# A two-batch attention and mixture-of-experts layer: one range flag per batch, a third pair of score banks, projections in strips of 32

**Profile.** One profiled execution on the slowest core, in us unless ns is written; L12 is line 12 of the kernel. 1 busy time (PEld: TensorE's weight loads), 2 busy tenths in 40 slices (PEclk: granted clock), 3 DMA queues, 4 the chain that ended last, 5 costly groups with the idle time before them and its releaser, 6 DMA issues.

```text
span 345.7 us, 13410 instructions
## 1 busy us (share of the span) xinstructions
PE 327.1 (95%) x5363; PEld 166.9 (48%) x5363; DVE 236.4 (68%) x655; ACT 297.4 (86%) x530; POOL 205.2 (59%) x271
## 2 busy tenths in 40 slices
PE   5888999999997999999999999999999999999995
PEld 5557423322322455555555555455555555543233
DVE  7998767686086835995389836994379835992383
ACT  1867798899896998999899998999989998999980
POOL 8446901777781476767667674477636675671920
PEclk9999999999999999999999999999999999999999
DMA  6495999741284555638465643646335634133702
GB/s 173 86 272 134 266 185 240 222 125 53 78 223 86 108 160 118 185 99 194 115 164 152 151 130 95 147 143 172 99 109 139 178 91 134 46 83 105 216 2 61
DMA packets 71594, 47.86 MB, mean 138 GB/s; under 512 B 31238, under 2 KB 65350, under 8 KB 71515
## 3 DMA queue, kind: packets, MB, share of 16 engines
q1 hardware_dynamic: 68347, 41.65, 48.1%
q0 software_dynamic: 2272, 4.69, 4.1%
q10 hardware_dynamic: 912, 0.66, 0.9%
HBM read 35.19 MB, written 11.98 MB: 136 GB/s over the span
## 4 chain that ended last, share of the span: by engine, by line
PE 57%; POOL 10%; DVE 9%; ACT 7%; SPq 6%; DMA 6%; issue 5%; ACTq 0%; POOLq 0%
PE ps L1429 20%; PE ps L1345 20%; PE ps L1373 10%; POOL xslot_dram L652 9%; ACT probs L811 5%; PE ps L1386 5%; DMA xslot_dram<-free_rows 4%; DVE ps L986 3%; DVE xn_row L874 2%; SPq L405 2%; ACT probs L815 1%; SPq L459 1%; PE ps L1407 1%; DMA xslot_dram<-xn_row,slot 1%; DVE st L852 1%
## 5 line engine op out<-in xcount | busy, mean ns | idle before, releaser
L811 ACT ACTIVATE probs<-ps 128x512 f32<-128x512 f32 x384 | 201.1, 611 | 20.3 <-DVE ps L986 15.1
L1429 PE MATMUL ps<-q_aug,k_aug 128*32 128x512 bf16 x2048 | 159.2, 381 | 5.4 <-ACT probs L815 0.8
L1345 PE MATMUL ps<-probs,v_aug 128*32 128x512 f32 x1024 | 131.9, 592 | 0.7 <-ACT probs L811 0.7
L1429 PEld LDWEIGHTS ps<-q_aug,k_aug 128*32 128x32 bf16 x2048 | 50.4, 95 | 120.0 <-ACT probs L811 79.7
L986 DVE SCALAR_TENSOR_TENSOR ps<-ps,ndelta,toep 128x256 f32<-128x256 f32 (+2 forms) x160 | 74.3, 514 | 38.4 <-PE ps L1429 37.2
L986 DVE SCALAR_TENSOR_TENSOR ps<-ps,toep 128x384 f32<-128x384 f32 (+2 forms) x160 | 64.6, 452 | 20.2 <-PE ps L1429 19.3
L815 ACT ACTIVATE probs<-ps 128x1024 f32<-128x1024 f32 x64 | 63.2, 1028 | 6.9 <-PE ps L1429 6.7
L684 POOL TENSOR_TENSOR gated<-gv_sb 128x256 f32<-128x256 f32 x39 | 28.4, 729 | 53.4 <-DVE gv_sb L1122 52.9
L658 POOL DMA_INDIRECT y_dram<-ytok,meta x39 | 39.1, 1004 | 15.1 <-DVE ytok L1133 9.6
L652 POOL DMA_INDIRECT xslot_dram<-xn_row,slot x32 | 31.2, 975 | 25.1 <-DMA xslot_dram<-free_rows 15.0
L1373 PE MATMUL ps<-room,w_ring 128*32 128x128 f32 x1248 | 40.9, 273 | 1.8 <-DVE room L1113 1.8
(11 more groups left out here) (143 smaller groups left out, 223.4 us busy)
## 6 DMA issues: line engine op xcount, KB each, us to landing
w_ring<-in_w_t SPq DMA_DIRECT2D x39, 256.0 KB, 3.5
w_ring<-in_w_t SPq DMA_DIRECT2D x39, 128.0 KB, 3.2
q_aug<-parts_dram SPq DMA_DIRECT2D x144, 32.0 KB
k_aug<-parts_dram SPq DMA_DIRECT2D x48, 96.0 KB
toep<-ext_dram SPq DMA_DIRECT2D x4, 768.0 KB, 11.7
parts_dram<-room SPq DMA_DIRECT2D x8, 384.0 KB, 3.9
xslot_dram<-free_rows SPq DMA_DIRECT2D x4, 650.0 KB, 12.5
room<-xslot_dram SPq DMA_DIRECT2D x36, 64.0 KB
```

The source lines that it names most:

```text
L811: act.activation(p[:, j2 * CHUNK:(j2 + 1) * CHUNK], ps[:, 2 * (h % 2) + j2, :], ACT.Exp, scale=QSCALE).then_inc(probs_ready, 1)
L1345: last = mm(ps[32 * h:32 * h + VROW, PV_BANKS[c], :], v_aug[:, b * BLOCKS + j, at:at + VROW], probs[:, (g % 2) * HG + h, j2 * CHUNK:(j2 + ...
L1429: last = mm(ps[strip:strip + 32, 2 * (h % 2) + j2, :], k_aug[:, h, j * P + strip:j * P + strip + 32], q_aug[:, h, c * CHUNK:(c + 1) * CHUN ...
```

**Timings so far.**

| quantity | value |
|---|---|
| time, median of 3 (lowest, highest) | 348.38 us (347.66, 348.88) |
| time of the profiled execution | 347.52 us |
| its span | 345.7 us |
| PE busy | 327.1 us, 95% |
| ACT busy | 297.4 us, 86% |
| DVE busy | 236.4 us, 68% |
| POOL (GpSimd) busy | 205.2 us, 59% |
| TensorE clock granted | 1.0 throughout |

**Reference program.**

```python
def attn(x, W_qkv, b_qkv, W_out, b_out, rel_bias):          # x: (2, 1024, 128)
    q, k, v = split(x @ W_qkv + b_qkv)                       # 16 heads of 8
    scores = einsum('bihd,bjhd->bhij', q, k) / sqrt(8)
    scores = scores + rel_bias[clip(i - j + 128, 0, 256)]    # per head
    return softmax(scores) @ v  ->  reshape @ W_out + b_out
def moe(x, Wg, W1, b1, W2, b2, W3, b3):                      # 8 experts, hidden 256
    topv, topi = top_k(x @ Wg.T, 2); w = softmax(topv)
    h = silu(x @ W1[e].T + b1[e]) * (x @ W2[e].T + b2[e])
    return sum over the two experts of w * (h @ W3[e].T + b3[e])
out = x + attn(layernorm(x)) + moe(layernorm(x))
```

**Modification.** The flag before the first step now covers batch 0 alone. The maxima of batch 1's queries and keys are taken by DVE in steps 1 to 3, its flag is computed around steps 10 to 12, and PE, DVE, GpSimd and the sync engine read it there and branch on it ahead of step 32, where batch 1's general path would stand. In the prologue the value projection of batch 0, its eviction, the exponential of the normalisation (with its table load) and small bias work stand before the transposes of batch 1; the value bias of batch 0 goes ahead of the last parts of chunks 2 and 3 on GpSimd; the loads of the first query and key operands stand ahead of the stores of chunk 1, and the store of chunk 2 ahead of the loads of the second halves. The expert tiles lie one step later, 17 to 57. In steps 7 to 10, 12 to 16 and 60 to 63 the scores rotate through three pairs of banks instead of two. Value projection, output projection and the tile biases are issued as four 32-row strips instead of one 128-row matmul. The expert results of chunks 2 and 3 are loaded and added before those of 0 and 1, and the projection of chunk 2 uses another bank.

The diff, cut to its core (the general path's functions, moved into one function per engine with the batch as argument, are left out):

```diff
-TILE_STEPS = [s for s in range(16, 57) if s not in (37, 45)]
+TILE_STEPS = [s for s in range(17, 58) if s not in (37, 45)]
...
+Y_ORDER = [*range(NCH - HALVES, NCH), *range(NCH - HALVES)]
...
+BOUND_STEPS = {1: [(2, 0)], 2: [(2, 1)], 3: [(3, 0), (3, 1)]}
+FLAG_STEP = GROUPS + PAIRS - 1
...
+WIDE_STEPS = [7, 8, 9, 10, 12, 13, 14, 15, 16, 60, 61, 62, 63]
...
+def score_pairs():
+
+    pairs, last, used = [], [None] * 3, []
+    for n in range(ITERS * GROUPS * HG):
+        free = range(3) if n // HG in WIDE_STEPS else range(2)
+        pair = min(free, key=lambda p: -1 if last[p] is None else last[p])
+        pairs.append(pair)
+        used.append(last[pair])
+        last[pair] = n
+    return pairs, used, last[2]
+
+
+PAIR_BANKS = 0, 2, 5
+PAIR_OF, USED_BY, LAST_WIDE = score_pairs()
+
+
+def score_bank(it, g, h):
+
+    return PAIR_BANKS[PAIR_OF[(it * GROUPS + g) * HG + h]]
...
-        qk_r = probs[:, 0:2, :].rearrange("p n (s t) -> p n s t", s=2)
+        qk_r = toep[:].rearrange("p h t -> p (h t)")[:, 2 * HG * NEAR:2 * HG * NEAR + 4 * CHUNK].rearrange(
+            "p (n s t) -> p n s t", n=2, s=2)
...
-        SUM_BANK, WARM_BANKS, LOGIT_BANKS = 4, (3, 7), (7, 5)
-        RANK_BANK, V_BANKS = 5, (5, 6)
-        PROJ_BANKS = 6, 6, 6, 5, 6
+        SUM_BANKS, SUM_COL, WARM_BANKS, LOGIT_BANKS = (2, 6), (0, 2 * P), (3, 4), (7, 5)
+        RANK_BANK, V_BANKS = 5, (2, 3, 5, 6)
+        PROJ_BANKS = 6, 6, 4, 5, 6
...
+                    load_q(b * NHG, half, [gen_reloaded[b]] * HALVES)
+
             store_parts(0)
             sp.wait_ge(far_ready, 2 * PARTS)
             sp.dma_start(far_dram, far).then_inc(far_stored, 16)
-            store_parts(1)
-
             sp.wait_ge(parts_stored[0], 32)
             sp.wait_ge(shift_stored, 16)
             load_q(0, 0)
             sp.wait_ge(far_stored, 16)
             load_k(0, 0)
+            store_parts(1)
+            store_parts(2)
             sp.wait_ge(parts_stored[1], 32)
             load_k(0, 1)
             load_q(0, 1)
-            store_parts(2)
             store_parts(3)
...
             sp.wait_ge(flag_ready, 1)
             fast = sp.value_load(fast_i[0:1, 0:1], min_val=0, max_val=1)
             with sp.If(fast < 1):
...
+                load_general(0)
...
             for s in range(ITERS * GROUPS):
+                if s == NHG * GROUPS:
+
+                    with sp.If(fast_late < 1):
+                        load_general(1)
                 step(s // GROUPS, s % GROUPS)
+                if s == FLAG_STEP + 2:
+
+                    sp.wait_ge(flag_ready, BATCH)
+                    fast_late = sp.value_load(fast_i[0:1, 1:2], min_val=0, max_val=1)
...
-                    for n in range(NCH):
+                    for n in Y_ORDER:
...
+            split_rest(0)
+            pool.wait_ge(b3_ready, 1)
+            pool.tensor_tensor(b3_r[:], b123_sb[:, GV:BIASES], b3_p[:, 0, :], ALU.subtract).then_inc(b3_ready, 1)
+            pool.iota(xn_row[:].bitcast(I32)[:, :, D], pattern=[[P, TILES]], base=0, channel_multiplier=1).then_inc(ids_ready, 1)
+            link(pool.memset(free_rows[:], 0.0))
+            pool.iota(free_rows[:].bitcast(I32)[:, :, D], pattern=[[P, RING]], base=TOPK * TOK, channel_multiplier=1).then_inc(zeros_ready, 1)
+            split_rest(1)
             pool.wait_ge(ld_bv, 16)
             for n in range(HALVES):
                 add_value_bias(n)
+            split_rest(2)
+            split_rest(3)
...
+            def save_v(n):
+
+                act.wait_ge(v_ready, n + 1)
+                act.activation(v_heads[:, CT * n:CT * (n + 1), :, 0:DK], ps[:, V_BANKS[n], :].rearrange("p (t h d) -> p t h d", h=HEADS, d=DK),
+                               ACT.Copy).then_inc(v_saved, 1)
+
             act.wait_ge(ld_consts, 16)
             act.wait_ge(ld_bqk, 16)
-            for n in (0, 2):
-                save_xt(n)
-                save_xt(n + 1)
-                if n == 0:
-                    root(1)
+            save_xt(0)
+            save_xt(1)
+            root(1)
+            save_qk(0)
+            save_mid(0)
+            save_qk(1)
+            act.wait_ge(v_clear, 1)
+            for n in range(HALVES):
+                save_v(n)
+            act.wait_ge(ld_b123, 16)
+            act.activation(b3_p[:, 0, :], b123_sb[:, GV:BIASES], ACT.Copy).then_inc(b3_ready, 1)
+            act.wait_ge(rstd_ready, BATCH)
+            act.activation(std0[:], rstd[:], ACT.Exp).then_inc(std_ready, 1)
+            act.activation(before[:], before_f, ACT.Copy).then_inc(before_ready, 1)
+            save_mid(1)
+            save_xt(2)
+            save_xt(3)
+            act.wait_ge(b3_ready, 2)
+            act.activation(b3_p[:, 1, :], b3_r[:], ACT.Copy).then_inc(b3_ready, 1)
+            for n in (2, 3):
                 save_qk(n)
                 save_mid(n)
-                save_qk(n + 1)
-                save_mid(n + 1)
-
...
-            for n in range(HALVES):
-                save_v(n, n)
-
-            act.activation(before[:], before_f, ACT.Copy).then_inc(before_ready, 1)
-            act.wait_ge(ld_b123, 16)
-            act.activation(b3_p[:, 0, :], b123_sb[:, GV:BIASES], ACT.Copy).then_inc(b3_ready, 1)
-            act.wait_ge(b3_ready, 2)
-            act.activation(b3_p[:, 1, :], b3_r[:], ACT.Copy).then_inc(b3_ready, 1)
-
-            act.activation(std0[:], rstd[:], ACT.Exp).then_inc(std_ready, 1)
-
-            act.wait_ge(split_q, NCH)
-            act.wait_ge(split_k, NCH)
+
...
+            def bound(n, side):
+
+                dve.wait_ge(qk_saved, 2 * n + side + 1)
+                return dve.tensor_reduce(absmax[:, side, n:n + 1], part[:, side, 0, n * CHUNK:(n + 1) * CHUNK], AX, ALU.max, apply_absolute_value=True)
...
             dve.wait_ge(ld_bqk, 16)
-            for n in (0, 2):
-                split(n)
-
-                if n == 0:
-                    normalise_input(1)
-                else:
-                    largest(0)
-                    places(0)
-                split(n + 1)
-                if n == 0:
-                    bias_room()
-                bound(n)
-                last = bound(n + 1)
-                if n == 0:
-                    save_logits(0)
...
-
-            link(dve.tensor_reduce(sq2[:], absmax[:], AX, ALU.max))
...
+            weigh_bound(0)
+            save_logits(0)
+            compare_bound(0)
+            split(2)
+            set_flag(0)
+            largest(0)
+            places(0)
+            split(3)
...
+                for n, side in BOUND_STEPS.get(g, []):
+                    bound(n, side)
...
+                if s == NHG * GROUPS:
+
+                    with dve.If(fast_late < 1):
+                        maximum_general(1)
                 step(it, g)
+                if s == FLAG_STEP - 1:
+
+                    weigh_bound(1)
+                    compare_bound(1)
+                if s == FLAG_STEP:
+
+                    set_flag(1)
+                    dve.wait_ge(flag_ready, BATCH)
+                    fast_late = dve.value_load(fast_i[0:1, 1:2], min_val=0, max_val=1)
...
                 for t in range(CT):
                     at = n * CHUNK + t * P
-                    last = mm(ps[:, bank, t * D:(t + 1) * D], xnT_back[:, at:at + P], wqkv_sb[:, 2 * D:3 * D], start=True, stop=True)
+                    for strip in range(0, P, 32):
+                        last = mm(ps[strip:strip + 32, V_BANKS[n], t * D:(t + 1) * D], xnT_back[:, at + strip:at + strip + 32],
+                                  wqkv_sb[:, 2 * D:3 * D], start=True, stop=True, tile_position=(0, strip))
...
+            def sum_bound(b):
+
+                pe.wait_ge(bound_ready, b + 1)
+                pe.wait_ge(xt_saved, 2 * NCH)
+                pe.wait_ge(ones_ready, 2)
+                if b == 1:
+                    pe.wait_ge(probs_ready, wide_until(1, PAIRS - 1) * 2 + 2)
+                mm(ps[0:HEADS, SUM_BANKS[b], SUM_COL[b]:SUM_COL[b] + 2], headsum, sq2[:], start=True, stop=True).then_inc(sum_ready, 1)
+
+            def count_heads(b):
+
+                pe.wait_ge(ok_ready, b + 1)
+                mm(ps[0:1, SUM_BANKS[b], SUM_COL[b] + 8:SUM_COL[b] + 9], okc[:, 5:6], onec[:], start=True, stop=True).then_inc(count_ready, 1)
...
+            for n in range(HALVES):
+                project_v(n)
...
             project_qk(2)
+            sum_bound(0)
 
             pe.wait_ge(logit_saved, 1)
             project_qk(3)
+            count_heads(0)
...
-            pe.wait_ge(xt_saved, 2 * NCH)
-            for n in range(HALVES):
-                project_v(n, n)
-            keep_warm(WARM_UP_FLAG, WARM_BANKS[0])
-
-            pe.wait_ge(bound_ready, 1)
-            pe.wait_ge(ones_ready, 2)
-            mm(ps[0:HEADS, SUM_BANK, 0:2], headsum, sq2[:], start=True, stop=True).then_inc(sum_ready, 1)
-            keep_warm(WARM_UP_FLAG, WARM_BANKS[0])
...
-            pe.wait_ge(ok_ready, 1)
-
```

(140 more changed lines are left out.)

135 lines of the change are left out of this document (50 added, 85 removed).

**After the run.** Run time stayed within half a per cent, up by 0.32%.

| | before | changed |
|---|---|---|
| median of 20 runs | 347.70 us (346.71 to 349.56) | 349.34 us (347.15 to 350.17) |
| ratio, 95% interval | 1 | 1.0032 [1.0016, 1.0047] |
| profiled execution, its span | 347.52 us, 345.7 us | 349.66 us, 347.9 us |
| PE, ACT busy | 327.1, 297.4 us | 321.0, 296.6 us |

What follows compares the result with a forecast made beforehand. PE was taken to pace steps with a tile, ACT those without. Gains 3 + 1.7 + 1.5 + 0.5 less costs 1.0 and 0.7 gave 5.0 us, from 348.4 to 343.4 us, range 339.8 to 347.0.

Steps and rivals of the forecast that it cites:

- First exponentials 3 us earlier: Prologue: maxima of chunks 2 and 3 and the table load move away, so first exponentials start 3 us earlier.
- The queues in steps 1 to 3 cost 0.7 us: Steps 1 to 3: the maxima added there and the crowded DMA queues cost 0.7 us.
- The strongest way to the other side: Second halves of keys and queries queue behind chunk 2's store; steps 2 and 4 wait; about 349.5 us; slower: chance 0.07.
- Third pair of banks, a gain of 1.7 us: Thirteen steps, mostly without tiles: less ACT idle waiting for scores, at most 3.3 us, of which 1.7 us was taken.
- Expert tiles one step later, a gain of 1.5 us: Start of the tiles: of PE's 1.8 us wait for the first turned tile, 1.5 us comes back.
- Second flag, a cost of 1.0 us: Middle of the kernel: PE, DVE and GpSimd read a second flag and branch, charged at 1.0 us.
- Strips and new order at the end, a gain of 0.5 us: The strips and the new order at the end together give 0.5 us.

**Why the prediction was wrong.**

The forecast was 343.4 us from 348.4, a gain of 5.0 us; the kernel became 0.32% slower (349.34 us, ratio 1.0032 [1.0016, 1.0047]).

**Main cause.** The change starts the steps earlier but leaves the bulk transfers that stand in front of the loads of the second iteration (steps 8 to 15): 2.6 MB of slot clears and 2.3 MB of bias tables. They were even issued 3 us later than before. PE was ready for the keys of step 8 4.5 us earlier, the keys landed 5.5 us later (74.65 us for 69.13), and the slack had been 3.2 us: PE stood 6.92 us. A second loss is at the end. There eight adds of 1.28 us on GpSimd were moved by one step, to in front of the normalisation of step 62, which DVE needs before it can prepare step 63: ACT stood 4.13 us for 0.45 before. With two of the table loads moved behind the keys and four of the adds behind the normalisation, nothing else touched, the kernel took 343.80 us, 1.36% faster than before (ratio 0.9864 [0.9822, 0.9906]). Each edit alone gave 0.9979 [0.9945, 1.0013] (tables) and 0.9973 [0.9938, 1.0008] (adds), against 1.0032 [1.0016, 1.0047] with neither.

Point by point:

- *First exponentials 3 us earlier.* Right: 3.25 us at step 0, and 4.25 us by step 7. Other profiled executions with this prologue gained 3.0 to 3.2 us, and 2.0 to 2.5 us where the granted clock had been 0.50 to 0.62 between 25 and 28 us.
- *The queues in steps 1 to 3 cost 0.7 us.* This is the step that failed, in its size and in its place. The stretch from step 0 to step 7 showed no cost and took 1.0 us less. The price came at step 8, where the change lost 6.89 us between the starts of steps 7 and 8. The profile before had shown it: a DMA share of 1.05 to 1.25 from 40 to 60 us, and the keys of the second iteration issued at 61.8 us, behind it all. A start that is 4 us earlier uses up the slack of 3.2 us, and in the changed kernel the clears started 3 us later as well.
- *The strongest way to the other side (second halves of keys and queries late, waits in steps 2 and 4, 349.5 us).* The time came out so by chance, not for that reason: steps 2 and 4 did not wait. With the sync engine's old order put back the wait ahead of step 8 fell to 1.43 us, but PE waited 1.83 us ahead of step 0 instead, its clock fell, step 1 started 4.25 us later, and the time was 349.21 us. The keys of step 8 landed 1.2 us earlier with it, of the 5.5 us that they were late. So the order among the small transfers was a small part of the cause; what made the clears start late beyond that is not shown.
- *Third pair of banks, a gain of 1.7 us.* Right: 1.9 us in the steps concerned, seen when the pair was taken away again (352.98 us).
- *Expert tiles one step later, a gain of 1.5 us.* Right in sign where it was looked for, and more: 2.8 us in steps 16 and 17 against the kernel before. What was missed is that moving 39 tiles by a step moves what comes behind them too. With the shift undone (and step 16 back at two pairs of banks) the end took 8.73 us from step 62 to the last exponential, and 12.39 us with it, while steps 16 and 17 took 13.0 us for 9.0: a gain and a loss of about the same size.
- *Second flag, a cost of 1.0 us.* Too high: steps 31 and 32, with the branch between them, took 9.66 us before and 9.72 us after. Its computation in steps 10 to 12 was not tried alone.
- *Strips and new order at the end, a gain of 0.5 us.* This step failed too, in its sign: the stretch from step 62 to step 63 lost 3.90 us to the adds, and 0.85 us more came after the last exponential. The last projection took 1.08 us in strips and 1.13 us without. The 0.85 us lies behind the last add of DVE, where the last stores go out (3.24 us for 2.35); it was not tried alone.

What held the gain down even with both edits is a third limit. The first tile needs the last of 32 scatters, which go out one after the other over 43 us from the moment that the slot clears have landed. That was 58.72 us before and 61.45 us after, so GpSimd was done with the last scatter at 101.8 and 104.5 us, and it landed at 104.9 and 107.0 us. In the five traces in which DVE stood for the first tile, the sync engine issued the tile's load 0.07 or 0.08 us after that landing, whether the steps were early or late. With the tables and the adds both moved the last scatter landed at 108.5 us, and steps 16 and 17 took 11.4 us for 9.0. No run made the scatters faster, so what that would give is not shown.

**What to carry to other kernels.**

When a stage is made to start earlier, list what the later stages will ask for and when each item can be there; a load without a wait in the profile may have little slack (3.2 us here, against steps that came 4.5 us earlier). Where the DMA share is at 1 for 20 us, look at the next load that stands behind it: what was gained ahead of it can be lost there, until bulk that is needed later moves behind that load. When work is shifted by a step, follow the in-order engine that closes it: what stood behind it in the program is shifted too.

**What the runs showed of the hardware.**

Transfers that the sync engine had issued held later ones back for 10 us. The third slot clear was issued at 43.71 us and landed at 58.98. The first keys of 96 KB were issued at 63.84 us and all were there at 74.65, and with 1.5 MB taken from in front of them they came 5.1 us earlier. The Trainium skill says in "DMA: Bandwidth & Descriptors", under "Queues, rings and completion order", that the sync engine owns one queue row, with one ring on each of the 16 DMA engines, and that each DMA engine consumes its descriptors in ring order. The trace agrees, in that the last of the keys (74.65 us) came behind the last of the tables (70.33 us).

The clears were slow for their bytes. Windows of the changed kernel (length, busy time of PE, PEld, DVE, ACT and POOL, granted clock, share of the DMA engines, GB/s):

```profile
50.00:55.00 5.00, 4.70 (x88) 1.94 (x82) 4.48 (x22) 4.22 (x6) 0.00 (x0) 1.00 1.22 182
...
60.00:65.00 5.00, 4.56 (x60) 1.35 (x52) 4.64 (x11) 4.54 (x10) 2.65 (x3) 1.00 1.05 367
...
70.00:75.00 5.00, 0.26 (x4) 0.17 (x8) 0.00 (x0) 0.00 (x0) 3.89 (x6) 0.57 0.55 169
75.00:80.00 5.00, 5.00 (x60) 1.97 (x56) 3.69 (x8) 3.29 (x7) 3.80 (x4) 0.75 0.22 67
```

With the engines full in both, 182 GB/s were moved while the clears were under way, and 367 GB/s after them. So how full the DMA engines are did not tell here how soon the queue would be empty.

A wait of 6.9 us also cost clock. The granted clock was 0.57 and 0.75 of full in the two windows around it, a mix of the levels of 1.2 and 2.4 GHz, and the first 16 score matmuls took 1.90 us where the next 16 took 1.04 us. The Trainium skill calls the throttled state the default one, which activity releases ("TensorE: Matmul & The Clock Gate", Part 1, "What's actually happening"). The trace agrees, in that the clock fell while PE stood and was back at 1.0 from 80 us on.
